# Three stages of a graph network rewritten together: attention additions half a step later, geometric additions spread with copies on ScalarE, experts computed feature-major

**Trace summary.** How to read it: one execution, slowest core, us unless ns; L and a number is a source line. 1 busy time by engine, 2 the same in 40 slices (tenths; PEclk the granted TensorE clock), 3 DMA queues, 4 the chain that set the end, 5 groups by cost and what they waited for, 6 DMA issues and landing times. The chain is left out here.

```text
span 4225.4 us, 47313 instructions
## 1 busy us (share of the span) xinstructions
PE 2753.3 (65%) x12540; PEld 1883.1 (45%) x12541; DVE 2441.5 (58%) x5663; ACT 1174.1 (28%) x4280; POOL 1494.0 (35%) x1405
## 2 busy tenths in 40 slices
PE   6445555277777762330873688888888269899970
PEld 3434443144544441220663355455554257576750
DVE  8645555398888972549021699889988420122211
ACT  0000000045555561010210244444444112233320
POOL 0877777365555520000000344444443032011124
PEclk9856665578788875655996799999999579999985
DMA  2232322876666632000001333333333052211112
GB/s 90 74 87 72 77 73 69 111 218 181 175 184 183 180 87 77 21 15 0 21 0 36 108 107 107 101 105 105 105 101 91 31 115 36 61 34 33 32 37 77
DMA packets 260903, 361.08 MB, mean 85 GB/s; under 512 B 115004, under 2 KB 191275, under 8 KB 260449
## 3 DMA queue, kind: packets, MB, share of 16 engines
q0 software_dynamic: 83488, 220.74, 19.9%
q1 hardware_dynamic: 143424, 133.26, 11.3%
q10 hardware_dynamic: 33790, 4.77, 1.0%
HBM read 325.04 MB, written 32.96 MB: 85 GB/s over the span
## 5 line engine op out<-in xcount | busy, mean ns | idle before, releaser
L1375 POOL DMA_INDIRECT g_rows<-h_d,src x416 | 397.2, 955 | 1331.3 <-SPq L1322 812.8
L307 POOL DMA_INDIRECT rec_d<-o_rec_in,o_place x400 | 485.8, 1215 | 254.0 <-issue 211.1
L1047 POOL DMA_INDIRECT a_strip<-kv_d,src x416 | 425.3, 1022 | 356.4 <-DVE x L1183 155.6
L1071 ACT ACTIVATE x<-a_strip,x 128x64 f32<-128x64 f32 x1664 | 408.5, 334 | 210.0 <-PE a_psv L1116 209.1
L1116 PE MATMUL a_psv<-x 128*125 128x260 f32 x832 | 298.0, 491 | 157.9 <-DVE agg L1210 132.2
L1452 PE MATMUL g_psa<-g_msg,g_hot 128*125 128x256 f32 x832 | 250.9, 427 | 109.8 <-DVE g_msg L1544 109.8
L391 PE MATMUL o_ps_base<-o_run,o_lo_hot_t 125*125 125x25 f32 x798 | 161.0, 350 | 217.8 <-DVE o_run L512 217.8
L1440 PE MATMUL g_pso<-w_o,g_ut 128*128 128x256 f32 x832 | 284.4, 424 | 1.9 <-ACT g_lk L1390 1.9
L1712 PE MATMUL ps_h_f<-h_t,w_f 128*128 x640 | 174.1, 433 | 161.4 <-DMA b_f<-in_L_ffn_b 136.7
L1116 PEld LDWEIGHTS a_psv<-x 128*125 128x125 f32 x832 | 172.7, 231 | 219.0 <-DVE agg L1210 129.7
L1407 ACT ACTIVATE g_msg<-g_vec,g_en 128x192 f32<-128x192 f32 x416 | 155.2, 443 | 370.8 <-DVE g_vec L1528 370.8
(11 more groups left out here) (384 smaller groups left out, 5392.4 us busy)
## 6 DMA issues: line engine op xcount, KB each, us to landing
a_row<-rows_d SPq DMA_DIRECT2D x104, 256.0 KB
o_row<-dst_rows_d SPq DMA_DIRECT2D x100, 244.1 KB
o_row_lo<-lo_rows_d SPq DMA_DIRECT2D x100, 122.1 KB
e_w<-in_L_ffn_W1p SPq DMA_DIRECT2D x8, 1024.0 KB, 17.0
e_w<-in_L_ffn_W2p SPq DMA_DIRECT2D x8, 1024.0 KB, 26.3
y_d<-e_y SPq DMA_DIRECT2D x56, 128.0 KB
a_strip<-kv_d,src POOLq DMA_INDIRECT x416
g_rows<-h_d,src POOLq DMA_INDIRECT x416
```

The lines of the kernel that those rows point to most:

```text
L307: pool.indirect_dma_start(out=m.rec_d[:, :], out_offset=bass.IndirectOffsetOnAxis(ap=place[s % RP][:, u:u + 1], axis=0), in_=rec_in[:, U * ...
L1047: pool.indirect_dma_start(out=strip[:, lane.start + u, place:place + 2, :].rearrange("p a d -> p (a d)"), out_offset=None, in_=m.kv_d[:, : ...
L1071: act.activation(msg[b][:, u, h, 0:HD], strip[:, lane.start + u, place, h * HD:(h + 1) * HD], ACT.Copy, scale=w[:, k * U + u, h:h + 1])
L1375: pool.indirect_dma_start(out=rows[r][:, u, 64:512], out_offset=None, in_=m.h_d[:, :], in_offset=bass.IndirectOffsetOnAxis(ap=m.src[:, s * ...
```

**Old kernel.**

| what | value |
|---|---|
| median of 3 runs | 4223.03 us (4218.73 to 4236.21) |
| the profiled execution, its time and its span | 4227.08 us, 4225.4 us |
| busy over the span: PE, DVE, ACT, POOL | 65%, 58%, 28%, 35% |
| L1183 (once a step of attention), first and last start | 820.8 and 1542.3 us |
| L1519 (once a step of the geometric stage), first and last start | 2368.9 and 3285.4 us |
| L2128 (once a tile of the experts), first and last start | 3638.2 and 4084.9 us |
| mean granted TensorE clock | 0.793 |

**Task.**

```python
# L0 gnn: attention over the edges
mod_k = K[src] + 0.2 * rel[:, None, :]
scores = jnp.einsum('ehd,ehd->eh', Q[dst], mod_k) / D ** 0.5
ex = jnp.exp(scores - segment_max(scores, dst)[dst])
agg = jax.ops.segment_sum(ex / denom[dst] * V[src], dst, num_segments=N)
# L1 gnn: messages of the edges
sc = jax.nn.leaky_relu(h0) @ lsc * INV_MUL
act = jax.nn.softmax(concatenate([sc, zeros(3 * MUL)]), axis=-1)
o0, o1 = _fctp(h0, h1, sh1, t2_00, t2_11, t2_01, t2_10)
agg = jax.ops.segment_sum(act * concatenate([o0, o1]), dst, num_segments=N)
# L1 ffn: private experts, top 2 of 8
h = gelu(jnp.einsum('bsd,edf->bsef', x, W1p) + b1p)
priv = jnp.einsum('bsef,efd->bsed', h, W2p) + b2p
routed = jnp.einsum('bsed,bse->bsd', priv, mask)
```

**Change tried.** Attention: the additions of tiles 2 and 3 of a step move into the next step, ahead of and behind `modify`; those of tiles 0 and 1 go behind `multiply` and `total`, so that other work of VectorE lies between any two. TensorE waits for each addition by itself. The rescaling has its own semaphore.

Geometric stage: the four additions are spread over the step, and the product of `ps_o` with `unit2` (L1532) becomes four scaled copies on ScalarE behind the exponentials, within the same `s_ex`.

Experts: the tile's first matrix is copied by VectorE to a fixed place (`own`), its 128x128 blocks are the weights and the transposed rows (128 columns) stream, so the hidden layer comes out feature-major and the eight transposes and the copy of it go away. Both `ps_h` and `ht` are double. The loops are unrolled, the gather takes its indices from `m.rows_of` directly, and the surplus turns behind the last tile go.

```diff
 # attention, TensorE and VectorE
-                pe.wait_ge(s_add, added(s, 2 * half))
                 for u in (2 * half, 2 * half + 1):
+                    pe.wait_ge(s_add, added(s, u) - 1)
                     pe.matmul(ps_v[u % 2][:, 0:H * HW], hot[b][:, u, :],
...
-            for now in range(STEPS + LAG + 1):
+            for now in range(STEPS + LAG + 2):
...
+                add(v - 1, 2, tiles)
                 if now < STEPS:
                     modify(now)
+                add(v - 1, 3, tiles)
+                if 0 <= now - LAG < STEPS:
+                    one_hot(now - LAG)
+                if 0 <= v < STEPS:
+                    tiles = node_tiles(v, ENGINE.DVE)
+                    if v and v % CS == 0:
+                        rescale(v // CS)
+                if now < STEPS:
                     multiply(now)
-                if v >= 0 and v % CS == 0 and v:
-                    rescale(v // CS)
-                if v >= 0:
-                    tiles = node_tiles(v, ENGINE.DVE)
-                    add(v, (0, 1), tiles)
                 if k == 0 and linked:
                     across(c)
+                if v < STEPS:
+                    add(v, 0, tiles)
                 if now < STEPS:
                     total(now)
...
-                if 0 <= now - LAG < STEPS:
-                    one_hot(now - LAG)
-                if v >= 0:
-                    add(v, (2, 3), tiles)
+                if v < STEPS:
+                    add(v, 1, tiles)
 # geometric stage, ScalarE
                 for u in range(U):
-                    last = act.activation(ex[b][:, u, :], ps_o[b][:, u, 192:256], ACT.Exp, bias=nm[b][:, u:u + 1],
-                                          accum_out=z[b][:, u:u + 1])
+                    act.activation(ex[b][:, u, :], ps_o[b][:, u, 192:256], ACT.Exp, bias=nm[b][:, u:u + 1],
+                                   accum_out=z[b][:, u:u + 1])
+                for u in range(U):
+                    last = act.activation(t1[:, u, :], ps_o[b][:, u, 128:192], ACT.Copy,
+                                          scale=m.unit2[:, s * U + u:s * U + u + 1])
                 last.then_inc(s_ex, 1)
 # geometric stage, VectorE: the order of a step
+                if not last:
+                    largest(s, b)
+                    negate(s, b)
                 if s + AHEAD < STEPS:
                     projected(s + AHEAD, (r + AHEAD) % R)
+                add(0)
+                if s + AHEAD < STEPS:
                     lead(s + AHEAD, (r + AHEAD) % R)
-                if not first:
-                    add_step(s - 1)
+                add(1)
...
+                add(2)
...
+                add(3)
...
-                dve.tensor_tensor(t1[:, :, :], ps_o[b][:, :, 128:192],
-                                  m.unit2[:, ds(s * U, U), None].to_broadcast([EP, U, 64]), ALU.mult
-                                  ).then_inc(s_t1, 1)
 # experts
+        flat = m.h_t.rearrange("p k n -> p (k n)")
+        own = [flat[:, b * 2 * FF:(b + 1) * 2 * FF].rearrange("p (k f) -> p k f", k=2) for b in range(2)]
...
-                for i in range(2):
+                for c in range(NF):
                     for k in range(2):
-                        last = pe.matmul(ps_h[:, i * 512:(i + 1) * 512], xt[b][:, k, :],
-                                         w1[:, e, k, i * 512:(i + 1) * 512], start=k == 0, stop=k == 1)
+                        last = pe.matmul(ps_h[b][:, c, :], own[b][:, k, c * 128:(c + 1) * 128], xt[b][:, k, :],
+                                         start=k == 0, stop=k == 1)
...
-                for c in range(NF):
-                    last = pe.transpose(ps_t[:, c, :], h[:, c * 128:(c + 1) * 128], m.ident[:, :])
...
+            for t in range(ET):
+                if t + 2 < ET:
+                    turn(t + 2)
+                if t + 1 < ET:
+                    layer1(t + 1)
+                if t == 0:
+                    pe.wait_ge(s_w2, 16 * (NE - EARLY))
+                layer2(t)
...
-                dve.tensor_copy(h[:, :], ps_h[:, :]).then_inc(s_hs, 1)
+            def choose(t):
+                e = expert(dve, t)
+                if t >= 2:
+                    dve.wait_ge(s_h, 2 * t - 2)
+                dve.tensor_copy(own[t % 2][:, :, :], w1[:, e, :, :]).then_inc(s_own, 1)
```

More of the change, by code:

```diff
@@ L1015, in build_attention @@
         s_add = sem("a_add")
+        s_scaled = sem("a_scaled")
         s_link = sem("a_link")
@@ L1025, in added @@
         def added(s, u):
-            return 1 + s * U + u + s // CS
+            return 1 + s * U + u
         def lanes(s):
@@ L1203, in one_hot, with add @@
                                   ).then_inc(s_hot, 1)
[L1205 to L1210, removed]
+            def add(s, u, tiles):
+                if s < 0:
+                    return
+                dve.wait_ge(s_mm, s * U + u + 1)
+                dve.wait_ge(s_add, added(s, u))
+                if u == 0 and s >= CS and s % CS == 0:
+                    dve.wait_ge(s_scaled, s // CS)
+                agg = m.agg[:, tiles[u], :, :].rearrange("p h d -> p (h d)")
+                dve.tensor_tensor(agg, agg, ps_v[u % 2][:, 0:H * HW], ALU.add).then_inc(s_add, 1)
             def rescale(c):
@@ L1216, in rescale @@
                 dve.wait_ge(s_fac, c + 1)
-                dve.wait_ge(s_add, added(c * CS, 0) - 1)
+                dve.wait_ge(s_add, added(c * CS, 0))
                 dve.tensor_tensor(m.agg[:, j, :, :], m.agg[:, j, :, :], fac[:, :, None].to_broadcast([P, H, HW]),
-                                  ALU.mult).then_inc(s_add, 1)
+                                  ALU.mult).then_inc(s_scaled, 1)
             def chain(c, n):
@@ L1284, in _ @@
             make(1)
-            for now in range(STEPS + LAG + 1):
+            tiles = None
+            for now in range(STEPS + LAG + 2):
                 c, k, v = now // CS - 1, now % CS, now - LAG - 1
@@ L1436, in out @@
                 if s >= 2:
-                    pe.wait_ge(s_t1, 2 * s - 2)
+                    pe.wait_ge(s_t1, s - 1)
                     pe.wait_ge(s_ex, s - 1)
@@ L1499, in addition, with add @@
                                   ).then_inc(s_sum, 1)
[L1501 to L1504, removed]
             def step(s, r):
                 b = r % 2
-                first = s == 0
-                largest(s, b)
-                negate(s, b)
+                last = s == STEPS
+                tiles = node_tiles_of(nc, m, s - 1, ENGINE.DVE) if s else None
+                def add(u):
+                    if tiles is not None:
+                        addition(s - 1, u, tiles[u])
@@ L1532, in step @@
-                dve.tensor_tensor(t1[:, :, :], ps_o[b][:, :, 128:192],
-                                  m.unit2[:, ds(s * U, U), None].to_broadcast([EP, U, 64]), ALU.mult
-                                  ).then_inc(s_t1, 1)
[L1535 to L1544, removed]
+                add(1)
+                if not last:
+                    dve.wait_ge(s_ex, s + 1)
+                    if s >= 2:
+                        dve.wait_ge(s_xm, s - 1)
+                    dve.tensor_tensor(vec[b].rearrange("p u (c k) -> p u c k", k=3),
+                                      ps_o[b][:, :, 64:128, None].to_broadcast([EP, U, 64, 3]),
+                                      m.unit[:, ds(s * U, U), None, :].to_broadcast([EP, U, 64, 3]), ALU.mult
+                                      ).then_inc(s_o01, 1)
+                    if s:
+                        dve.wait_ge(s_msg, s)
+                    dve.scalar_tensor_tensor(rz[:, :], en[b][:, :], 192.0, z[b][:, :], ALU.mult, ALU.add
+                                             ).then_inc(s_rz, 1)
@@ new lines, in step @@
+                add(2)
+                if not last:
+                    dve.wait_ge(s_o01, s + 1)
+                    dve.tensor_tensor(vec[b][:, :, :], vec[b][:, :, :], rows[r][:, :, 320:512], ALU.add
+                                      ).then_inc(s_vec, 1)
+                    dve.wait_ge(s_rz, 2 * s + 1)
+                    dve.reciprocal(rz[:, :], rz[:, :]).then_inc(s_rz, 1)
+                add(3)
+                if not last:
+                    dve.tensor_tensor(t1[:, :, :], t1[:, :, :], ps_o[b][:, :, 0:64], ALU.add).then_inc(s_t1, 1)
+                    if s >= 2:
+                        dve.wait_ge(s_prod, 2 * s - 2)
+                    dve.wait_ge(s_rz, 2 * s + 2)
+                    for u in range(U):
+                        dve.tensor_scalar(hot[b][:, u, :], m.iota[:, 0:P], m.rec[:, ds(s * U + u, 1), R_LO],
+                                          rz[:, u:u + 1], ALU.is_equal, ALU.mult)
+                    dve.wait_ge(s_t1, s + 1)
+                    dve.tensor_tensor(msg[b][:, :, 0:64], t1[:, :, :], ex[b][:, :, :], ALU.mult).then_inc(s_msg, 1)
@@ L1549, in _ @@
                 lead(s, s)
-            for s in range(STEPS):
+            for s in range(STEPS + 1):
                 step(s, s % R)
-            add_step(STEPS - 1)
 @stage
```

(150 more changed lines are left out.)

4 lines of the change are left out of this document (removed).

**Predicted.** VectorE was taken to bound attention, VectorE and TensorE closely the geometric stage, and TensorE never to wait in the experts. Gains of 65 + 65 + 25 = 155 us gave 4068 us, range 4010 to 4120.

**Effect.** The kernel took 3984.17 us (3983.34 to 3985.29, 4 runs); the kernel before took 4222.82 us beside it. The profiled execution has a span of 3983.2 us and a mean granted clock of 0.807.

A forecast was written before the change was run, and what follows sets the result against it.

The forecast's parts named there:

- attention, body: Attention steps: spreading VectorE's additions takes about 0.7 us out of a step, 73 us over 104 steps, counted as 65.
- geometric stage: Geometric stage: VectorE loses about 1.3 us of an 8.9 us step, but TensorE limits the gain; counted as 65 us.
- experts: Experts: transposes go, first layer becomes 128-column passes; 0.3 to 0.9 us a tile gained, counted as 25 us.
- the gaps between neighbours: Attention: a following addition waits 0.21 us, independent neighbours overlap about 0.08 us; about 0.7 us a step, 73 us.
- The correction for a low clock: Attention: some gain taken off for steps in which TensorE's clock is low, from 73 to 65 us.
- the ceiling: Geometric stage: TensorE can only give back its wait for the message, 109.8 us in all.
- the price of the copies: Geometric stage: four ScalarE copies, about 0.9 us, delay `vec` and the relu TensorE needs, so some gain is lost.
- The two first copies of weights: Experts: two first copies ahead of the tiles, allowed for in counting the gain as 25 us.
- The strongest way to the other side: Experts: 128-column passes at 0.19 us lose 85 us, first two stages give back only 60: 4248 us; no separate chance.

**Why the prediction was wrong in size and right in direction.**

The change made the kernel faster by 239 us (4222.8 to 3984.2 us), where 155 us had been forecast, with a range that began at 4010 us. The main cause of the gain is that VectorE's additions no longer stand next to each other, each waiting for the one before. With the additions spread and nothing moved to ScalarE, the geometric stage took 782.7 us instead of 916.5 (part of it through the clock, see below), less than the 811.0 us of the whole change; with attention's additions put together again in pairs, 43.8 of its 75.9 us were lost. The largest thing that the forecast left out is a second gain from the same change: TensorE waits less, and its clock stays more at the upper level. Keeping TensorE busy with useless products in the kernel before was worth 27.0 us in the geometric stage and 12.8 us in attention's tail.

The stages' pieces, in us (a stage from the first to the last start of one instruction in the profile):

| term | forecast | measured in the trace | of which clock, by the run with TensorE kept busy |
|---|---|---|---|
| attention, body | 65 | 75.9 | none tried |
| attention, tail | not counted | 18.1 | 12.8 |
| geometric stage | 65 | 105.5 | 27.0 |
| experts | 25 | 44.3 | none (granted clock 1.00 in both) |

**Attention's body: near in sum, in part by luck.** The forecast took 0.7 us out of each step, all from the gaps between neighbours: the 0.21 us that an addition waits for the one before, and the overlap of about 0.08 us that independent neighbours have. The regular step went from 6.51 to 5.71 us, by 0.80. With the additions in pairs at their new, later places it was 6.32 us, so 0.61 us of it are the gaps. Over the body the gaps are worth 43.8 us, where 73 had been worked out. The other 32.1 of the 75.9 us are the later place, for which there was no term. There VectorE waits less for TensorE's sums (61.0 us in all before, 15.1 with the pairs, 20.4 after), above all in the one step of eight that rescales `agg`: 7.94 us before, 6.67 with pairs, 6.05 spread. One term too large and one left out came near the right sum together.

The Trainium skill, "VectorE: DVE Perf Modes", section "The DRAIN you can't avoid", says of eight chained copies that a semaphore after each "costs nothing extra here", and in the same section that an operation that is not held starts earlier. No run here times a chain of copies. In this trace an addition that waits for the one just ahead starts 0.63 us after it, with 0.21 us idle, while an independent operation behind an addition starts after about 0.34 us, 0.08 us before the addition ends. So for these additions of PSUM sums the wait has a price, and independent work between them avoids it.

**The correction for a low clock had the wrong sign.** The forecast took 8 us off attention's gain for steps in which TensorE's clock is low. No run tried the clock in attention's body, but everywhere else that it was tried it gave time back. Before the change TensorE waited about 1 us in each geometric step for the message, and in 19 of 103 steps its products then ran at half speed (a pair of passes of 512 columns took 1.97 instead of 1.07 us), so that the step took 10.05 instead of 8.54 us. When three useless products were put into that wait, in the kernel as it was before the change, all 19 long steps went away and the stage fell from 916.5 to 889.5 us. The change shortens the wait itself and also has no such step. The forecast divided the stage's time by its steps, 8.9 us, and so mixed two kinds of steps; the distances of one line's starts would have shown them. The Trainium skill, "TensorE: Matmul & The Clock Gate", section "A second HAM failure mode: psum-queue depth-cycling", describes a kernel in which the clock swung between its levels with short idle times between groups of products. This trace agrees, with waits of about 1 us ahead of the sums (1.00 and 1.13 us in the two steps shown), though most steps kept the upper level behind the same wait.

**Attention's tail was forgotten.** The sums run eleven steps behind the rest, so the last steps of attention only sum, and the eleven first have no additions and gained nothing (53.5 us before, 53.9 after). The forecast multiplied by 104 steps and had no term for what comes behind them. This tail fell from 71.3 to 53.2 us, with the granted clock at 0.53 and 0.81. With useless products in the kernel before, it took 58.5 us at the old order.

**The geometric stage: two terms off, the ceiling and the price of the copies.** The forecast argued that TensorE could give back only its wait for the message, 109.8 us, and took off some 45 us for the four copies that moved to ScalarE, which left 65. This ceiling is the step that failed most. With the additions spread and the product left on VectorE the stage gave back 133.8 us (916.5 to 782.7), 24 us more than the wait. The ceiling held the time of TensorE's own passes fixed, but those behind the wait run at half speed in the 19 long steps, and that is worth 27.0 us by the run with TensorE kept busy. The same shows in the distances of their starts: from the pair of 512 columns to the next sums it took 119.0 us in the whole stage before, and 102.3 us in the changed kernel.

The copies cost 28.3 us (811.0 against 782.7), where 45 had been taken off. They free 0.31 us of VectorE a step and put 0.95 us in front of the relu, for which TensorE then waits (32.4 us in all, 1.9 before and 1.9 without them). So they are no gain once the additions are spread. With the additions together, as before the change, they were no loss: that kernel took 847.2 us in the stage, 69.3 us less than the kernel before, with no more than one long step behind the first. The gains of the two edits do not add up, and each depends on whether the other is there.

**Experts: right in mechanism, counted too low.** The forecast let the eight transposes go and gave the first layer 3.6 to 4.1 us a tile in passes of 128 columns, where it had taken 3.6. With 1.04 us for the transposes, its own figures make 0.5 to 1.0 us a tile, and not the 0.3 to 0.9 it stated, nor the 0.45 it counted. By the distances of starts the transposes took 0.87 us and are gone, and the first layer takes 3.57 us instead of 3.44, 0.112 us a pass. From one tile's last addition to the next it is 7.25 us instead of 7.97. With the last tile, behind which the surplus turns are gone and which takes 3.5 us, the mean is 7.17 instead of 7.98, and the stage 44.3 us shorter. The two first copies of weights, for which something had been taken off, do not show (the stretch ahead of the first tile's end grew by 0.4 us). The strongest way to the other side, passes at 0.19 us, did not come. No run took this part of the change apart.

What stays open: whether a better clock in the body of attention (0.81 to 0.87) has a part in its 75.9 us, how much of the 5.3 us left in the tail is the order, and what it is worth that the changed geometric stage, in every version that ran, also makes the sum of `t1` and `ps_o` ahead of the one-hots. None of these was tried.

**What to carry to other kernels.**

Before a mean step is multiplied, list the distances between starts of one line, and see which steps hold the work that is to become cheaper. A cluster of longer steps in which TensorE's products run at half speed is time that a change may get back by filling or shortening TensorE's waits, and a few useless products in the wait of the old kernel measure it. Additions into the same tile from one engine are best placed with independent work between any two, even where the engine is busy 89% of the time. An operation is moved to an engine with room only after looking at what that engine does next: here 0.95 us in front of a relu cost more than the 0.31 us that it freed.

**What the runs showed of the hardware.**

- More work made the kernel faster: three unused products in each geometric step took 89.3 us of TensorE's busy time and brought the kernel to 0.9938 of its time (0.9921 to 0.9955).
- In f32, with a new block of 128x128 weights for each product, passes of 128 columns start every 0.112 us in the experts, those of 256 columns every 0.216 us, and those of 512 columns every 0.429 us. So the same number of columns in passes of 128 takes about 4% longer than in passes of 512.
- With the geometric additions in one block and the copies on ScalarE, TensorE still waited 38.8 us for messages in all (109.8 us before the change), but only one step behind the first was above 9.5 us, and the stage's granted clock was 0.99.
